# Second layer's front: two directions' rows in one matmul and split, PSUM copies in the direction's order, a buffer of F per half

**Profiler page.** How to read it: one execution, slowest core, us unless ns; L and a number is a source line. 1 busy time by engine, 2 the same in 40 slices (tenths; PEclk the granted TensorE clock), 3 DMA queues, 4 the chain that set the end, 5 groups by cost and what they waited for, 6 DMA issues and landing times. The chain is left out here.

```text
span 15564.8 us, 152765 instructions
## 1 busy us (share of the span) xinstructions
PE 11089.6 (71%) x35656; PEld 5567.7 (36%) x35656; DVE 12225.2 (79%) x11212; ACT 6948.6 (45%) x8851; POOL 10825.2 (70%) x5782
## 2 busy tenths in 40 slices
PE   6537777777777777766677777777777777668466
PEld 3322222222222222243333333333333334366355
DVE  2339999999999999644799999999999997242355
ACT  6544444444444444424444445444444444213144
POOL 0019999999999999200699999999999995004100
PEclk6769999999989999767899999999999999758755
DMA  3337777777777787532566666666666665343411
GB/s 103 100 96 190 191 195 190 196 190 196 190 196 190 190 198 190 151 102 66 151 187 187 189 187 186 187 187 188 189 187 187 187 188 165 82 137 90 101 52 46
DMA packets 1051902, 2482.60 MB, mean 160 GB/s; under 512 B 290401, under 2 KB 388969, under 8 KB 1033649
## 3 DMA queue, kind: packets, MB, share of 16 engines
q1 hardware_dynamic: 1051057, 2473.45, 58.9%
HBM read 2234.19 MB, written 238.73 MB: 159 GB/s over the span
## 5 line engine op out<-in xcount | busy, mean ns | idle before, releaser
L791 POOL TENSOR_TENSOR l1s_p<-l1s_h,l1s_c 128x704 f32<-128x704 f32 x2304 | 3821.0, 1689 | 121.3 <-PE l1s_psY L630 105.1
L791 POOL TENSOR_TENSOR l0s_p<-l0s_h,l0s_c 128x1024 f32<-128x1024 f32 x1536 | 3578.5, 2349 | 81.9 <-PE l0s_psY L630 75.5
L630 PE MATMUL l1s_psY<-l1s_p,l1s_ident 128*128 128x512 f32 (+1 forms) x9216 | 3446.5, 509 | 98.8 <-DVE l1s_yacc L855 89.3
L630 PE MATMUL l0s_psY<-l0s_p,l0s_ident 128*128 128x512 f32 x6144 | 3194.7, 654 | 118.2 <-DVE l0s_yacc L855 108.3
L722 ACT ACTIVATE l1s_a<-l1s_dt,l1s_A 128x704 f32<-128x704 f32 x2304 | 1955.2, 849 | 2526.8 <-DVE l1s_h L844 2520.5
L722 ACT ACTIVATE l0s_a<-l0s_dt,l0s_A 128x1024 f32<-128x1024 f32 x1536 | 1713.5, 1116 | 2538.4 <-DVE l0s_h L844 2524.6
L630 PEld LDWEIGHTS l1s_psY<-l1s_p,l1s_ident 128*128 128x128 f32 x9216 | 1743.8, 208 | 1667.5 <-issue 1405.1
L844 DVE TENSOR_TENSOR_SCAN l0s_h<-l0s_a,l0s_h,l0s_b 128x1024 f32<-128x1024 f32 x936 | 2173.3, 2342 | 0.0
L844 DVE TENSOR_TENSOR_SCAN l1s_h<-l1s_a,l1s_h,l1s_b 128x704 f32<-128x704 f32 x1248 | 2064.2, 1673 | 0.0
L630 PEld LDWEIGHTS l0s_psY<-l0s_p,l0s_ident 128*128 128x128 f32 x6144 | 1262.3, 209 | 1539.9 <-issue 1254.8
L829 DVE TENSOR_TENSOR l1s_b<-l1s_du,l1s_psB 128x704 f32<-128x704 f32 x1872 | 1625.4, 868 | 191.0 <-PE l1s_psB L620 151.0
(11 more groups left out here) (312 smaller groups left out, 15748.8 us busy)
## 6 DMA issues: line engine op xcount, KB each, us to landing
l1s_c<-bc SPq DMA_DIRECT2D x2304, 352.0 KB, 3.7
l0s_c<-bc SPq DMA_DIRECT2D x3072, 256.0 KB, 4.3
l1s_brow<-bc SPq DMA_DIRECT2D x432, 352.0 KB, 4.9
l0s_brow<-bc SPq DMA_DIRECT2D x576, 256.0 KB, 5.3
signs<-l0a_sg SPq DMA_DIRECT2D x32, 768.0 KB, 9.8
l0b_S<-signs SPq DMA_DIRECT2D x16, 1536.0 KB, 12.4
a<-l2b_A SPq DMA_DIRECT2D x16, 1536.0 KB
l2c_A<-a SPq DMA_DIRECT2D x32, 768.0 KB, 11.2
```

What stands on the lines that cost most here:

```text
L630: mm = nc.tensor.matmul(psY[:, x:y], ident[:], p[:, n % PB, x:y], start=(n == 0), stop=(n == N - 1))
L791: nc.gpsimd.tensor_tensor(p[:, n % PB, :], h[:, n, :], c_[:, i % CB, :], ALU.mult).then_inc(p_made, 1)
```

**Old kernel.**

| | us |
|---|---|
| median of 3 runs | 15584.98 |
| lowest, highest | 15567.19, 15589.65 |
| the profiled execution | 15566.66 |
| its span | 15564.8 |
| mean granted TensorE clock, share of full | 0.85 |
| VectorE busy | 12225.2 (79% of the span) |
| TensorE busy | 11089.6 (71%) |
| GpSimd busy | 10825.2 (70%) |
| ScalarE busy | 6948.6 (45%) |

**Computes.**

```python
xf = jnp.fft.rfft2(x, axes=(1, 2), norm='ortho')         # 64 x 33 frequencies
x1 = jnp.stack([xf.real, xf.imag], axis=4).reshape(B, H, Wf, 2 * C)
xz = x1 @ in_proj_w.T                                     # 192 -> 768
xc, z = jnp.split(xz, 2, axis=-1)
xc = depthwise_conv3x3(xc, conv_w); u = jax.nn.silu(xc + conv_b)
x_hw = u.reshape(B, D, L)                                 # L = 64 * 33 = 2112
x_wh = u.transpose(0, 1, 3, 2).reshape(B, D, L)
x_hwwh = jnp.stack([x_hw, x_wh], axis=1)
xs = jnp.concatenate([x_hwwh, jnp.flip(x_hwwh, -1)], 1)   # four directions
x_dbl = jnp.einsum('bkdl,kcd->bkcl', xs, x_proj_w)        # 44 rows per direction
dts, Bs, Cs = jnp.split(x_dbl, [R, R + N], axis=2)        # R = 12, N = 16
...                                                       # the scan, a later stage, reads these rows
```

**Change tried.** The directions go in pairs. `wx` holds the weights of directions 0 and 1 in one stationary of 108 columns (44, a gap of 20 of zeros, 44), and of 2 and 3 in another, so that one matmul makes both directions' rows in partitions 0 to 43 and 64 to 107, and one bfloat16 copy or subtraction of the split takes all 108 partitions. There are two passes of six chunks in a batch where there were four. The chunks are whole image rows (11, 11, 11, 11, 10, 10), and each is copied out of PSUM by two ScalarE copies, one for each direction, whose destination view in `val` is the direction's own order, so the separate reordering copy is gone. F has one buffer and one semaphore for each half, and its loads are issued a batch ahead. The stores of a pair are issued together, ten at a time. GpSimd clears `val` once, for the gap's partitions.

```diff
@@ -1364,44 +1364,40 @@
 def gated_branch(nc, f_in, table_in, win_in, cpar_in, wx_in, u_out, z_out, b_out, bc_out, r_out):
 
 
-    M = 44
+    M, GAP, MP = 44, 64, 108
     ZB = 4
+    ROWS = (0, 11, 22, 33, 44, 54, 64)
+    RC = len(ROWS) - 1
     CP, NP = 8 * WF, 8
     with ExitStack() as ctx:
         t = Names(nc, ctx, "l1b")
-        F = t.sb("F", [128, 32, 96])
+        F = [t.sb(f"F{i}", [128, 32, 96]) for i in range(2)]
         table = t.sb("table", [128, 2 * WF])
         x1 = t.sb("x1", [96, 2, LF])
         win = t.sb("win", [96, 2, 768])
         cpar = t.sb("cpar", [128, 3, 10])
-        wx = t.sb("wx", [128, 3, 4, M])
+        wx = t.sb("wx", [128, 3, 2, MP])
         pad = t.sb("pad", [128, 3, HF + 2, WF + 2])
         acc = t.sb("acc", [128, 3, LF])
         u = t.sb("u", [128, 3, LF])
         zt = t.sb("zt", [128, ZB, CP])
-        val, rest = [t.sb(f"val{i}", [M, LF]) for i in range(2)], [t.sb(f"rest{i}", [M, LF]) for i in range(2)]
-        parts = [t.sb(f"parts{i}", [32, 3, LF], BF16) for i in range(2)]
+        val, rest = [t.sb(f"val{i}", [MP, LF]) for i in range(2)], [t.sb(f"rest{i}", [MP, LF]) for i in range(2)]
+        parts = [t.sb(f"parts{i}", [MP, 3, LF], BF16) for i in range(2)]
         psF = [t.ps(f"psF{i}", (96, 4, 2, WF)) for i in range(2)]
         psX = [t.ps(f"psX{i}") for i in range(2)]
         psM = [t.ps(f"psM{i}") for i in range(2)]
         sem = t.sem
-        weights_loaded, f_loaded, cols_mm, x1_made, proj_mm, pad_made, z_made = map(
-            sem, ("weights_loaded", "f_loaded", "cols_mm", "x1_made", "proj_mm", "pad_made", "z_made"))
-        tap_done, u_made, u_stored, rows_mm, val_made, hi_made, rest_made, mid_made, rest2_made, lo_made, cleared, in_order = map(
+        weights_loaded, cols_mm, x1_made, proj_mm, pad_made, z_made = map(
+            sem, ("weights_loaded", "cols_mm", "x1_made", "proj_mm", "pad_made", "z_made"))
+        tap_done, u_made, u_stored, rows_mm, val_made, hi_made, rest_made, mid_made, rest2_made, lo_made, cleared, val_cleared = map(
             sem, ("tap_done", "u_made", "u_stored", "rows_mm", "val_made", "hi_made", "rest_made", "mid_made", "rest2_made",
-                  "lo_made", "cleared", "in_order"))
+                  "lo_made", "cleared", "val_cleared"))
+        f_loaded = [sem("f_loaded0"), sem("f_loaded1")]
         z_stored, stored = [sem(f"z_stored{i}") for i in range(ZB)], [sem(f"stored{i}") for i in range(2)]
-        RC = 6
-        RW = LF // RC
-
-        def order(v, k):
-            v = v.rearrange("p (h w) -> p h w", w=WF)
-            if k % 2:
-                v = v.rearrange("p h w -> p w h")
+
+        def in_image_order(v, k):
+            v = v.rearrange("p (w h) -> p h w", h=HF) if k % 2 else v.rearrange("p (h w) -> p h w", w=WF)
             return v[:, ::-1, ::-1] if k >= 2 else v
-
-        def rows_of(v, k):
-            return v.rearrange("p (a b) -> p a b", b=HF if k % 2 else WF)
 
         t.start()
         with nc.Block() as block:
@@ -1412,11 +1408,11 @@
 
                 def load(b, half):
 
-                    sp.wait_ge(cols_mm, START + b * 16 + half * 8)
+                    sp.wait_ge(cols_mm, START + b * 16 - 16 + half * 8 + 8)
                     for ri in (1, 0):
-                        sp.dma_start(F[ri * 64:ri * 64 + 64],
+                        sp.dma_start(F[half][ri * 64:ri * 64 + 64],
                                      f_in[b, ri * 64 + half * 32:ri * 64 + half * 32 + 32, :].rearrange(
-                                         "k (w c) -> w k c", c=96)).then_inc(f_loaded, 16)
+                                         "k (w c) -> w k c", c=96)).then_inc(f_loaded[half], 16)
 
                 def store_z(b):
                     for pair in range(0, 3 * NP, 2):
@@ -1431,25 +1427,27 @@
                         sp.dma_start(u_out[b, m * 128:(m + 1) * 128, :], u[:, m, :]).then_inc(u_stored, 16)
 
                 def store_rows(b):
-                    for k in range(4):
-                        sp.wait_ge(lo_made, START + b * 4 + k + 1)
-                        sp.dma_start(r_out[b, k], val[k % 2][32:44, :]).then_inc(stored[k % 2], 16)
-                        sp.dma_start(bc_out[b, k], val[k % 2][0:32, :]).then_inc(stored[k % 2], 16)
-                        for i in range(3):
-                            sp.dma_start(b_out[b, k, 32 * i:32 * i + 32, :], parts[k % 2][:, i, :]).then_inc(stored[k % 2], 16)
+                    for j in range(2):
+                        sp.wait_ge(lo_made, START + b * 2 + j + 1)
+                        for k in (2 * j, 2 * j + 1):
+                            o = k % 2 * GAP
+                            sp.dma_start(r_out[b, k], val[j][o + 32:o + 44, :]).then_inc(stored[j], 16)
+                            sp.dma_start(bc_out[b, k], val[j][o:o + 32, :]).then_inc(stored[j], 16)
+                            for i in range(3):
+                                sp.dma_start(b_out[b, k, 32 * i:32 * i + 32, :], parts[j][o:o + 32, i, :]).then_inc(stored[j], 16)
 
                 load(0, 0)
                 load(0, 1)
+                load(1, 0)
+                load(1, 1)
                 store_z(0)
-                load(1, 0)
                 with sp.Fori(0, 2) as b:
                     store_u(b)
-                    load(b + 1, 1)
+                    load(b + 2, 0)
+                    load(b + 2, 1)
                     store_z(b + 1)
-                    load(b + 2, 0)
                     store_rows(b)
                 store_u(2)
-                load(3, 1)
                 store_z(3)
                 store_rows(2)
                 store_u(3)
@@ -1458,7 +1456,7 @@
                     sp.wait_ge(s, START + 4 * 24 // ZB * 16)
                 sp.wait_ge(u_stored, START + 4 * 3 * 16)
                 for s in stored:
-                    sp.wait_ge(s, START + 8 * 80)
+                    sp.wait_ge(s, START + 4 * 160)
 
             @block.tensor
             def _(pe):
@@ -1468,10 +1466,10 @@
 
                     for g in range(16):
                         if g % 8 == 0:
-                            pe.wait_ge(f_loaded, START + b * 64 + g // 8 * 32 + 32)
+                            pe.wait_ge(f_loaded[g // 8], START + b * 32 + 32)
                         pe.wait_ge(x1_made, START + b * 16 + max(g - 1, 0))
                         for j in range(4):
-                            mm = nc.tensor.matmul(psF[g % 2][:, j].rearrange("c r w -> c (r w)"), F[:, (4 * g + j) % 32, :],
+                            mm = nc.tensor.matmul(psF[g % 2][:, j].rearrange("c r w -> c (r w)"), F[g // 8][:, (4 * g + j) % 32, :],
                                                   table[:], start=True, stop=True)
                         mm.then_inc(cols_mm, 1)
                     pe.wait_ge(x1_made, START + b * 16 + 16)
@@ -1491,12 +1489,13 @@
 
                 def rows(b):
                     pe.wait_ge(u_made, START + b * 3 + 3)
-                    for k in range(4):
+                    for k in range(2):
                         for c in range(RC):
 
-                            pe.wait_ge(val_made, START + (b * 4 + k) * RC + c - 1)
+                            pe.wait_ge(val_made, START + (b * 2 + k) * RC + c - 1)
+                            x = slice(ROWS[c] * WF, ROWS[c + 1] * WF)
                             for m in range(3):
-                                mm = nc.tensor.matmul(psM[c % 2][0:M, 0:RW], wx[:, m, k, :], u[:, m, c * RW:(c + 1) * RW],
+                                mm = nc.tensor.matmul(psM[c % 2][0:MP, 0:(ROWS[c + 1] - ROWS[c]) * WF], wx[:, m, k, :], u[:, m, x],
                                                       start=m == 0, stop=m == 2)
                             mm.then_inc(rows_mm, 1)
 
@@ -1509,6 +1508,7 @@
             @block.scalar
             def _(act):
                 act.wait_ge(cleared, START + 1)
+                act.wait_ge(val_cleared, START + 2)
 
                 def project(b):
                     for g in range(16):
@@ -1538,32 +1538,33 @@
                         act.wait_ge(tap_done, START + b * 27 + 9 * m + 9)
                         if m == 0:
                             act.wait_ge(u_stored, START + b * 48)
-                            act.wait_ge(rows_mm, START + b * 4 * RC)
+                            act.wait_ge(rows_mm, START + b * 2 * RC)
                         nc.scalar.activation(u[:, m, :], acc[:, m, :], ACT.Silu, bias=cpar[:, m, 9:10]).then_inc(u_made, 1)
 
                 def rows(b):
 
-                    for k in range(5):
-                        it, q = b * 4 + k, k % 2
-                        if k < 4:
-
-                            act.wait_ge(stored[q], START + (b * 2 + k // 2) * 80)
+                    for k in range(3):
+                        it, q = b * 2 + k, k % 2
+                        if k < 2:
+
+                            act.wait_ge(stored[q], START + b * 160)
                             for c in range(RC):
```

(39 more changed lines are left out.)

**Outcome.** The edit saved 1.7% of the run time.

| | before | after |
|---|---|---|
| median, us | 15587.31 (15567.19 to 15592.63, 4 runs) | 15319.67 (15315.43 to 15324.73, 4 runs) |
| span of the profiled execution | 15564.8 | 15319.1 |
| the stage, from its first load to the first load of the scan behind it | 753.4 | 507.1 |
| one cycle, from u to u | 177.8 | 113.6, then 113.1 |
| from the first `mid` copy behind the convolution to the next u | 67.0 | 13.05 |

The ratio is 0.9834, with a 95% interval of 0.9822 to 0.9847: 1.7% faster, 268 us. The stage shows 246.4 us of it. Everything outside the stage took 14811.4 us in the profile before and 14812.0 in the one after.

What follows compares the result with a forecast made beforehand. The second layer's front was taken as bound by a chain through ScalarE and VectorE. Savings of 194 (three cycles), 50 (end) and 10 (first batch) sum to 254 us of 15585: likeliest 15331 us, range 15295 to 15375.

Steps and rivals of the forecast that it cites:

- The main cause: Behind the convolution in each cycle: both passes' matmuls and copies fit under it, leaving about 13.2 us instead of 67.0.
- A buffer of F per half: ScalarE's wait for the second half of F falls from 11.8 us to 0.8, 11.0 saved per cycle.
- the first batch: The first batch of the second layer's front saves its F wait too, about 10 us.
- Reordering copies: Behind the convolution: these copies, 3.98 us each for the transposed ones, vanish; their stride moves into the PSUM copies.
- Transposed PSUM copies: ScalarE's copies out of PSUM: an estimated 0.8 us instead of 0.46, hidden under the matmuls' 1.9 us a chunk.
- the strongest way to a slower kernel: Transposed-order copies stall on their stride, 48 needing over 5 us each on the path: 15620 us; slower given 0.02.
- Wider stationary: Row matmuls of the paired passes on TensorE: 1.9 us a chunk, twelve chunks 22.7 us after the last u.
- Three cycles: From u to u, each cycle loses 67.0 - 13.2 + 11.0 = 64.8 us, and three cycles 194.
- The end: From the last u to the last store group: about 40 us (22.7, 13.7 and 3.5) instead of 89.9, 50 saved.

**Why the prediction was right, and which term was off.**

**The main cause.** The stage, the second layer's front, was bound by a chain through ScalarE and VectorE: projection, convolution, splits, u. Doing two directions in one pass, with the reordering gone, cut what stood behind the convolution from 67.0 us to 13.05 in each cycle. With the pairs alone it was 18.7, and the stage fell from 753.4 to 585.3 us, 168.1 of the 246.4 that the whole change took off it. The cause has two sides. Four passes over two sets of row buffers had to wait for stores and then leave PSUM behind the convolution; two passes over two sets don't. And a copy or subtraction over 108 partitions costs what one over 32 does (VectorE 2.350 against 2.347 us), so half as many remain. Of the 48.3 us between 67.0 and 18.7, the first side holds 33.1 (12.1 of store waits, 21.0 of two passes out of PSUM, of which some 5 come from TensorE at half its clock after standing idle) and the second 15.2. That a pass which waits for a buffer costs that much was tested: with one set of buffers for the two passes the stage took 601.6 us, 94.5 more, of which 22 of the 26 us a cycle were the store wait and the second pass. Not tested are four unpaired passes with a buffer set each; by the same rows they would keep the 33.9 us of splits and reordering, where the pairs alone keep 18.7 (an estimate).

**A buffer of F per half: right in place, read a little low.** The forecast was that a ScalarE wait of 11.8 us in the projection falls to 0.8 and moves the convolution forward, 11 us in each of three cycles and 10 in the first batch, 43 together. It did fall to 0.84. Putting the single buffer back into the changed kernel cost 49.1 us of the stage, since there the wait grows to as much as 15.3 us. With the pairs alone and one F it was 14.6 and 14.8, against 11.2 and 11.8 behind the unpaired stores. That the late load meets the burst of paired stores is probable and was not tested by itself.

**Reordering copies: on the path, but worth less than their length.** Ordered PSUM copies alone took 27.9 us off the stage (7.2 a cycle, against 9.9 us of copies removed), and dropping the reordering from the paired kernel took 29.2 (from 585.33 to 556.16). So the reordering is worth nearly the same with and without the pairs. The steps 168.1, 29.2 and 49.1 make 246.4 because each starts where the one before it ends; F per half was not run without the pairs, so whether these two interact is not shown.

**Transposed PSUM copies.** They were estimated at 0.8 us instead of 0.46 and hidden under TensorE's 1.8 to 1.9 us a chunk. They took up to 0.82, and the two copies of a chunk 1.29, with 0.54 us of waiting for TensorE between chunks. The Trainium skill, "SBUF — State Buffer", section "Door 1: The DMA port swizzle", says that accesses which leave a 16-byte line each time pay a penalty, and here a transposed write steps by 256 bytes; the trace agrees in direction, a factor of 1.8 (0.82 against 0.46), and no more, so the strongest way to a slower kernel, 48 transposed copies of over 5 us each, didn't happen. Its price was off as well: 48 times 5 us make 240, which would bring 15331 to about 15571; the 15620 that it was given needs 6.0 us a copy.

**Wider stationary.** One matmul for two directions was taken to stream at the old pace, and a chunk of three did: 1.83 us for 363 columns, 1.78 for 352 before, from one copy's start to the next, in proportion to the columns. That is what the Trainium skill states in "TensorE: Matmul & The Clock Gate", section "Part 2: What happens when you issue a matmul": the time goes by the columns of the moving operand. The weight load grew from 120 to 173 ns (medians) and stayed under the matmuls.

**The sum.** Three cycles were to lose 194 us; they lost 193 (177.8 to about 113.4 each). The first batch was to save 10 and saved 8.7. The end was the term that was mis-sized: 50 us were forecast and 45.1 came (44.8 us from the first row matmul to the last store group, against 89.9). From the last batch's first row matmul to the last copy out of PSUM, 26.7 us passed and not 22.7; the last split took 13.15 and not 13.7; and the last store group was issued 5.0 us behind the last split copy and not 3.5, since the queue was still issuing the stores of the pass before, and the five stores ahead of the group took 4.1 us. About 2.9 us of the first are TensorE's clock, as the stretches of the kernel after show (us, busy (count), granted clock, DMA share, GB/s):

```profile
7178.00:7184.50 6.50, 0.00 (x0) 0.50 0.88 198
7184.50:7188.50 4.00, 3.98 (x7) 0.50 0.91 195
7188.50:7192.00 3.50, 3.50 (x10) 0.77 1.02 377
7192.00:7198.00 6.00, 6.00 (x22) 1.00 0.79 329
```

TensorE had been idle for 26.5 us, and its first four microseconds of rows ran at a granted clock of 0.50, the 1.2 GHz level: the first eight chunks took 17.33 us, where eight took 14.48 in the cycles, at a granted clock of 1.00. The forecast's 1.9 us a chunk came from the same place in the kernel before, where the slow stretch was shorter (0.56 in the first four microseconds, 1.00 behind them); why it was longer after the change is open.

**What stays open.** The forecast sum was 254 us; the stage lost 246.4, and the medians differ by 268. The profiled execution before was itself at the low end of its runs (15566.7 us against a median of 15587), and in thirteen later runs the kernel before had a median of 15576.58, 257 us above the changed one. Over the six kernels profiled, the time outside the stage scattered from 14811 to 14837 us, though nothing there was changed. So the 21 us between the stage and the medians can't be put down to the change, and no run here explains them.

**What to carry to other kernels.**

Look for the long operation that the other engines' work waits behind, here VectorE's convolution, and count what is left behind it in each cycle: that stretch is what a change is worth, not the busy time it removes. If passes outnumber the buffer sets, the surplus passes run behind that operation, and their waits for stores join the chain. Here, packing two directions' rows into idle partitions removed both, and halved the split work, because copies and subtractions over 108 partitions cost what they cost over 32. A copy on a path that alternates between two engines is worth less than its length when the other engine's step runs beside it: 7.2 us of 9.9 here.

**What the hardware showed beyond what was expected.**

- With one buffer of F in the changed kernel, two loads of F behind a burst of 23 stores took 6.1 and 6.6 us to issue; in the kernel before, behind 13 stores, the same two took 2.9 and 3.1. The wait for them was 14.8 and 15.3 us against 11.2 and 11.8.
- A ScalarE copy that writes float32 with a stride of 256 bytes took 0.82 us for 363 elements against 0.46 for the straight one, a factor of 1.8. The transposed read over 2112 elements costs a factor of 2.0 (3.98 against 1.95 us).
- Row matmuls that came after 11.0, 20.9, 22.9 and 26.5 us without a matmul ran their first four microseconds at a granted clock of 0.50, 0.50, 0.56 and 0.50. Those that followed other matmuls within 0.92 us ran at 1.00.
